# Two-layer attention and mixture-of-experts kernel: where the first layer's gating and the second attention's first projections are placed

## What was changed

Layer 0: the rows of all eight batches are normalized, scaled, transposed and gated during the first four batches of attention, two batches of rows in each. For batches of rows 2 to 7 ScalarE normalizes in place of VectorE. The two halves are routed in batches 2 and 4, spread over the batch, in place of batches 3 and 7. GpSimd scatters all rows after its last scaling. The expm rounds are spread otherwise, and the transposes and the rotation of the expert weights lie within batches 5 to 7. Tiles `w_qkv`, `w_e2T`, `gA`, `gE` and others now share the storage of the second attention's first operands (`qk_first`).

Layer 1: the projections of batch 0 are issued at the end of the dense part and stored by ScalarE. The last batch's normalization, its logits and the routing are done within batch 0 of the attention, one step after each score's maximum. The scatters of its rows start 42 steps (of 128) later.

```diff
-    for bt in range(B):            # GpSimd, layer 0
-        pool.tensor_tensor(xh[...], xn_all[...], rs2[par][...], ALU.mult).then_inc(a_xh, 1)
-        if bt >= 5:
-            for g in range((bt - 5) * TT, (bt - 4) * TT):
-                scatter(g)
...
+            for j in range(2, B):
+                if j + 1 < B:
+                    scales(j + 1)
+                scale_rows(j)
...
+            for h in range(2):
+                pool.wait_ge(a_sl, h + 1)
+                pool.wait_ge(t_zf[h], 16)
+                for g in range(h * NTH, (h + 1) * NTH):
+                    scatter(g)
...
+        ROUNDS = ({1: 0, 8: 1}, {1: 2, 8: 3}, {1: 4, 8: 5}, {1: 6, 8: 7}, {1: 8, 5: 9, 8: 10},
+                  {1: 11, 5: TURNED, 8: SQUARED}, {1: SQUARED + 1, 5: SQUARED + 2, 8: SQUARED + 3},
+                  {1: SQUARED + 4, 3: SQUARED + 5, 5: SQUARED + 6})
+        ROUTES = (2, 4)
...
+                if early:                       # TensorE, batch bt < 4
+                    gate(2 * bt, TT * E0)
+                    gate(2 * bt + 1, 0)
...
+                if not more:                    # last batch
+                    rotate_weights(0)
+                    rotate_weights(1)
...
+            pe.wait_ge(f_h, CT)                 # end of the dense part
+            values_of(psum[0])
+            pair_of(psum[1], 0)
+            pair_of(psum[2], 1)
+            next_T(B - 3)
+            next_scores(B - 3)
+            for g in range(2, 5):
+                pair_of(psum[(g + 1) % NU], g)
+            next_T(B - 2)
+            next_scores(B - 2)
+            for g in range(5, HEADS):
+                pair_of(psum[(g + 1) % NU], g)
...
-            v_part(mixed_bank(0), 0)            # start of the second attention
-            for g in range(HEADS):
-                if g:
-                    pe.wait_ge(mb_free, g)
-                project(mixed_bank(1 + g), g, 0)
...
+        MIXED_FIRST = {**MIXED, 2: (ROWS_T, 0), 5: (LOGITS, 0), 10: (RANKS, 0)}
+        FIRST_SCATTER = SH * 2 + 10
...
+                    if k == 0:                  # ScalarE, after the first exponentials
+                        norm_rows(act, B - 1)
...
+            def route(k):                       # VectorE, after the maximum of score k
+                if k == 0:
+                    shift_rows(dve, B - 1)
+                elif k == 6:
+                    last_logits(use_no[0, 5])
+                elif k in (7, 8):
+                    choose(k - 7)
+                elif k == 11:
+                    counts(use_no[0, 10])
+                elif k in (12, 13, 14):
+                    first_blocks(k - 12)
+                elif k in (15, 16, 17):
+                    slots(k - 15)
+                elif k in (18, 19, 20):
+                    block_experts(k - 18)
```

More of the change, by code:

```diff
@@ L81, in recurrent_d2_kernel @@
         zero = sb("zero", [P, D])
+        qk_first = sb("qk_first", [P, HEADS * T])
+        vt_first = sb("vt_first", [P, 3 * NT * E0])
+        sc3, tie3 = (sb(n, [P, NT, E1]) for n in ("sc3", "tie3"))
+        mm3, mt3 = (sb(n, [P, NT]) for n in ("mm3", "mt3"))
+        ve3, r3, nb3 = (sb(n, [P, TT]) for n in ("ve3", "r3", "nb3"))
+        mv3 = sb("mv3", [P, TT, 2])
         tri = sb("tri", [P, P])
@@ L151, in recurrent_d2_kernel @@
         t_z = sem("t_z")
-        t_zf = sem("t_zf")
+        t_zf = [sem(f"t_zf{i}") for i in range(3)]
         blk = ctx.enter_context(nc.Block())
@@ L206, in _ @@
             sp.dma_start(w_2[:, :, :], W2.rearrange("e (c p) d -> p (e c) d", p=P)).then_inc(ld_late, 16)
[L207 to L210, removed]
+            fill(sp, 1, x_half[1], NBH)
+            fill(sp, 2, x_sorted, NB)
         @blk.gpsimd
@@ L323, in step, with scales @@
                 pool.wait_ge(st_pool, n[0])
[L325 to L330, removed]
-                step(pool.tensor_scalar(ve[:, :], var, EPS, None, ALU.add))
[L332 to L335, removed]
+            def scales(j):
+                mean, var = mv_st[:, j, :, 0], mv_st[:, j, :, 1]
+                tiles = slice(j * TT, (j + 1) * TT)
+                r1, r2, nb = rs1[:, tiles], rs2[:, tiles], nb1[:, tiles]
+                pool.wait_ge(bn_ok, j + 1)
+                if j:
+                    pool.wait_ge(st_ok, j)
+                step(pool.tensor_scalar(ve[:, :], var, EPS, None, ALU.add))
+                pool.tensor_tensor(r1, ve[:, :], half_neg[:, 0:TT], ALU.pow).then_inc(r1_ok, 1)
+                pool.wait_ge(r1_ok, j + 1)
+                if j > 1:
+                    step(pool.tensor_tensor(nb, mean, r1, ALU.mult))
+                    pool.tensor_scalar(nb, nb, -1.0, None, ALU.mult).then_inc(nb_ok, 1)
+                step(pool.tensor_tensor(ve[:, :], r1, r1, ALU.mult))
@@ L359, in _ @@
             scales(0)
-            for bt in range(B):
[L361 to L374, removed]
+            scale_rows(0)
+            pool.memset(zero[:, :], 0.0).then_inc(t_z, 1)
+            scales(1)
+            scale_rows(1)
+            scales(2)
+            pool.memset(ab2_bc[:, D:DX], 0.0).then_inc(aux_ok, 1)
+            for j in range(2, B):
+                if j + 1 < B:
+                    scales(j + 1)
+                scale_rows(j)
+                if j == 2:
                     pool.memset(ones[:, :], 1.0).then_inc(t_cst, 1)
@@ L482, in turn_weights, with rotate_weights, rotate_biases @@
                 mm.then_inc(wt_mm, 1)
+            def rotate_weights(q):
+                pe.wait_ge(r_ev, G - 1 + 2)
+                pe.wait_ge(wt_ev, 3)
+                if q > 1:
+                    pe.wait_ge(w_ok, q - 1)
+                for i in range(3):
+                    mm = pe.matmul(psum[q % 2][:, i * DX:(i + 1) * DX], w_e2T[:, 3 * q + i, :], rotx[:, :],
+                                   start=True, stop=True)
+                mm.then_inc(r_mm, 1)
+            def rotate_biases(q):
+                if q == 0:
+                    pe.wait_ge(wt_ev, 4)
+                for i in range(3):
+                    e = 3 * q + i
+                    mm = pe.matmul(psum[(2, 4)[q]][:, i * DX:(i + 1) * DX], eb2T[:, e:e + 1].broadcast_to([P, P]),
+                                   rotx[:, :], start=True, stop=True)
+                mm.then_inc(r_mm, 1)
             def gate(bt, at):
@@ L498, in ranks, with batch @@
                 mm.then_inc(a_rt, 1)
-            def batch(bt, par, more, rounds):
+            def batch(bt):
+                par, more, early = bt % 2, bt + 1 < B, bt < EARLY
+                rounds = ROUNDS[bt]
                 def after(i):
[L502 to L509, removed]
+                    if i in rounds:
+                        pe.wait_ge(a_xT, bt + 2 if i == 1 or not more else bt + 3)
+                        exp_round(rounds[i])
                 pe.wait_ge(a_xT, bt + 2)
@@ L556, in batch @@
                 scores(2)
[L557 to L560, removed]
+                if early:
+                    turn_xh(2 * bt + 1, 0)
                 turn(1)
                 after(5)
+                if bt == 6:
+                    turn_weights(1, bt)
                 if not more:
-                    turn_weights(0)
+                    turn_weights(3, bt)
                 values(0)
@@ L566, in batch @@
                 scores(3)
+                if bt in ROUTES:
+                    ranks(ROUTES.index(bt))
                 after(7)
-                if not more:
-                    turn_weights(1)
+                if bt == 5:
+                    turn_weights(0, bt)
                 turn(2)
                 values(1)
+                if early and 2 * bt + 2 < B:
+                    turn_xh(2 * bt + 2, 0)
                 after(8)
-                if not more:
-                    turn_weights(2)
@@ L575, in batch @@
                 turn(3)
-                if more:
-                    if bt == B // 2 - 1:
+                if early:
+                    if bt == ROUTES[0]:
                         pe.wait_ge(a_rt_free, 1)
-                    if bt == 0:
-                        gate(0, TT * E0)
-                    gate(bt + 1, 0)
+                    gate(2 * bt, TT * E0)
+                    gate(2 * bt + 1, 0)
                 values(2)
                 after(9)
+                if bt == 6:
+                    turn_weights(2, bt)
@@ L584, in batch @@
                 if not more:
-                    turn_weights(3)
+                    rotate_weights(0)
+                    rotate_weights(1)
                 values(3)
[L588 to L592, removed]
+            for bt in range(B):
+                batch(bt)
             pe.wait_ge(a_p, B * TT + 2)
[L594 to L601, removed]
@@ L602, in _ @@
-            for q in range(2):
-                for i in range(3):
-                    e = 3 * q + i
-                    mm = pe.matmul(psum[2 - q][:, i * DX:(i + 1) * DX], eb2T[:, e:e + 1].broadcast_to([P, P]),
-                                   rotx[:, :], start=True, stop=True)
-                mm.then_inc(r_mm, 1)
```

(199 more changed lines are left out.)

408 lines of the change are left out of this document (209 added, 199 removed).

## The computation

```python
xn = _layernorm(x)                       # x: 8 batches of 512 rows, 128 wide, fp32
s = causal_attention(xn, W, b)           # layer 0: one head of 128
g = silu(xn + mix(abel, nonabel))        # abel: dense 128-512-128; nonabel: top 2 of 6 experts,
x = x + s * g                            #   times four matrix exponentials (expm of 128x128)
xn = _layernorm(x)
s = attention(xn, Mq, Mk, Mv)            # layer 1: 8 heads of 64, softmax over the query axis
g = silu(xn_top1_of_8_experts)           # W1 128x512, relu, W2 512x128
x = x + s * g
```

## The kernel as it stood

| what | value |
|---|---|
| median of 3 runs | 748.44 us (747.85 to 749.85) |
| profiled execution | 754.12 us, span 752.4 us |
| busy PE, DVE, ACT, POOL | 641.5, 514.8, 397.5, 445.5 us |
| chain that ended last | PE 43%, POOL 21%, issue 15%, DVE 12% |
| mean granted TensorE clock | 0.954 of full speed |

### Profiler output for the unedited kernel

One profiled execution on the slowest core, in us unless ns is written; L12 is line 12 of the kernel. 1 busy time (PEld: TensorE's weight loads), 2 busy tenths in 40 slices (PEclk: granted clock), 3 DMA queues, 4 the chain that ended last, 5 costly groups with the idle time before them and its releaser, 6 DMA issues.

```text
span 752.4 us, 19550 instructions
## 1 busy us (share of the span) xinstructions
PE 641.5 (85%) x6221; PEld 453.7 (60%) x6222; DVE 514.8 (68%) x1349; ACT 397.5 (53%) x1102; POOL 445.5 (59%) x651
## 2 busy tenths in 40 slices
PE   4996869588588888895679999998999999999993
PEld 3775657477587666674425555555999844454442
DVE  5787853947776635898488788786444476777784
ACT  2542442234244344775137767775444376777794
POOL 7441798489818879975016666423333167767692
PEclk9998998979999999997599999999999999999997
DMA  9992001126457631110000000000222101111110
GB/s 255 277 306 79 24 30 40 39 70 138 92 100 137 129 78 35 33 25 15 29 4 25 29 23 26 24 2 13 64 69 70 54 23 37 31 30 30 29 44 15
DMA packets 69466, 48.34 MB, mean 64 GB/s; under 512 B 8011, under 2 KB 63750, under 8 KB 69382
## 3 DMA queue, kind: packets, MB, share of 16 engines
q1 hardware_dynamic: 62332, 34.09, 17.4%
q0 software_dynamic: 6144, 12.63, 7.0%
q10 hardware_dynamic: 906, 0.55, 0.3%
HBM read 24.00 MB, written 23.24 MB: 63 GB/s over the span
## 4 chain that ended last, share of the span: by engine, by line
PE 43%; POOL 21%; issue 15%; DVE 12%; ACT 3%; DMA 3%; SPq 1%; DVEq 1%; POOLq 0%; ACTq 0%
PE bank L1657 9%; PE bank L1616 5%; PE bank L1709 5%; PE bank L1718 4%; POOL pool_xy L974 4%; PE bank L1642 4%; POOL vs L1567 3%; PE bank L1043 3%; PE bank L1033 3%; DMA xg<-x_half 2%; POOL x_half L354 2%; POOL spacer L969 2%; POOL xn_all L1546 2%; ACT pb L1777 1%; PE bank L1023 1%
## 5 line engine op out<-in xcount | busy, mean ns | idle before, releaser
L1777 ACT ACTIVATE pb<-bank,nmx 128x512 f32<-128x512 f32 x256 | 173.0, 689 | 67.0 <-DVE nmx L1908 66.6
L1908 DVE TENSOR_REDUCE nmx<-bank 128x2 f32<-128x1024 f32 x128 | 154.8, 1215 | 6.7 <-PE bank L1657 6.0
L1567 POOL TENSOR_TENSOR vs<-vt,rz 128x256 f32<-128x256 f32 x128 | 78.4, 615 | 118.4 <-DVE rz L1884 114.7
L1657 PE MATMUL bank<-qk 64*128 64x512 f32 x512 | 131.4, 623 | 7.8 <-ACT pb L1777 5.6
L1657 PEld LDWEIGHTS bank<-qk 64*128 64x128 f32 x512 | 42.6, 185 | 63.2 <-ACT pb L1777 32.3
L1125 ACT ACTIVATE turns<-bank,cols 128x128 f32<-128x128 f32 x148 | 46.2, 363 | 65.1 <-PE bank L1033 34.7
L1642 PEld LDWEIGHTS bank<-pb,vs 128*32 128x32 f32 x2048 | 54.2, 110 | 38.0 <-issue 22.4
L354 POOL DMA_INDIRECT x_half<-pool_xy,slot x64 | 62.5, 977 | 19.7 <-issue 10.5
L1642 PE MATMUL bank<-pb,vs 128*32 128x128 f32 x2048 | 69.7, 275 | 2.5 <-POOL vs L1567 2.2
L1777 ACT ACTIVATION_READ_ACCUMULATOR pb<-bank,nmx 128x1 f32 x256 | 53.0, 207 | 0.0
L1596 POOL COPY xn_all<-w 128x512 f32 x39 | 23.9, 613 | 47.8 <-PE bank L1709 47.8
(11 more groups left out here) (254 smaller groups left out, 1387.0 us busy)
## 6 DMA issues: line engine op xcount, KB each, us to landing
y_half<-ys SPq DMA_DIRECT2D x74, 64.5 KB
x_half<-zero SPq DMA_DIRECT2D x2, 2368.0 KB, 21.2
xg<-x_half SPq DMA_DIRECT2D x74, 64.0 KB
x_sorted<-zero SPq DMA_DIRECT2D x1, 2496.0 KB, 19.0
xn_all<-x_sorted SPq DMA_DIRECT2D x39, 64.0 KB, 1.8
y_sorted<-xn_all SPq DMA_DIRECT2D x39, 64.0 KB, 1.6
x_all<-in_L_attn_x_dram SPq DMA_DIRECT2D x8, 256.0 KB, 6.2
w<-in_L_ffn_W_dram SPq DMA_DIRECT2D x1, 2048.0 KB, 11.4
```

What stands on the lines that cost most here:

```text
L1567: pool.tensor_tensor(vs[s][:, :, :], vt[bt % 2][:, n // 2 % TT, :, :].rearrange("p j d -> p (j d)") .unsqueeze(1).broadcast_to([P, 2, D]), ...
L1657: mm = pe.matmul(psum[score_banks(k) + ab], qk[bt % 2][half, 1, h, 2 * m:2 * m + 2, :].rearrange("p a k -> p (a k)"), qk[bt % 2][half, 0, ...
L1777: act.activation(pb[s + ab][:, :], psum[score_banks(k) + ab], ACT.Exp, bias=nmx[:, s + ab:s + ab + 1], scale=1.0, accum_out=zz[:, s + ab:s ...
L1908: dve.tensor_reduce(nmx[:, s:s + 2], banks[:, score_banks(k):score_banks(k) + 2, :], AX.X, ALU.max, negate=True).then_inc(n_mx, 1)
```

## A guess before measuring

At both places changed, order was taken to bound the kernel, not an engine's throughput. From 748.4 us, 11 us less in the first place and 12 us less in the second gave 725 us, expected between 709 and 738.

## Measured

The kernel now needs 3.0% less time.

The kernel after takes 725.37 us, the median of four runs (723.1 to 726.02), against 748.14 us of before on the same chip: 22.8 us less. The ratio is 0.9697, 95% interval 0.9664 to 0.9731. Its profiled execution took 725.33 us (span 723.7).

A forecast was written before the change was run, and what follows sets the result against it.

The forecast's parts named there:

- 11 us less from layer 0: First attention and rotation: scaling, early half 1 routing and moved rotation save time, minus 6 us given back for doubled gating.
- 12 us less from layer 1: Dense part's end and second attention: 21 us saved before the first score, minus charges of 5 us and 4 us.
- Rows scaled ahead of the scatters remove 7.5 us of waits: First attention: TensorE waits 7.5 us, three times, for GpSimd scaling rows between scatters; scaling all rows first removes it.
- Half 1's early scatters remove a wait of 4.6 us: Border of the expert halves: routing half 1 in batch 4 lets GpSimd scatter without a break, removing 4.6 us.
- The rotation moved into the last batches brings 5 us: After the first attention: rotation holds TensorE about 9 us; moving most into the last batches removes about 5 us.
- The doubled gating costs 6 us: Early batches of the first attention: they carry twice the gating, to which 6 us are given back.
- Projections in the gap bring 21 us: Dense part's end to second attention's first score: projections there and postponed routing start it at about 365 us, 21 us less.
- The first batch of the second attention costs 5 us more: It takes up postponed work; some 3 us of matmuls and 9 us of VectorE steps don't fit free; charge 5 us.
- the late last scatter: Layer 1: the last scatter leaves with the fourth batch's last step and holds up the first expert block, 4 us.

## Afterwards

### Why the prediction's total was right and its terms were not

The forecast was 725 us, 11 us less from layer 0 and 12 us less from layer 1. The kernel takes 725.37 us, but the parts are others, and that they sum to the forecast is luck. With layer 0's part of the change alone it took 733.64 us where the kernel before took 756.57 us, 22.9 us less by the medians and 20.7 us by the ratio; by the traces everything behind the dense part gained 7.2 us.

The main cause of the gain is in the first attention: the routing of the expert halves, a string of small dependent steps on VectorE, no longer stands in one piece ahead of what a batch itself waits for. With the routing put back in one piece ahead of the maxima of batches 2 and 4, and nothing else changed, the kernel took 739.2 us in place of 731.34 us; those two batches grew by 11.2 us together, and TensorE's waits for the softmax from 6.9 us to 14.7 us (13.2 us in the kernel before). The first expert block started 12.6 us later (2.3 us of that is batch 0's varying length); the change had brought it forward by 14.3 us. Up to that block TensorE was idle for 26.6 us of the first attention before and for 15.7 us after, by the traces, although batches 0 to 2 grew by 11.3 us.

- *Rows scaled ahead of the scatters remove 7.5 us of waits.* The mechanism fits the traces, and the size depends on how it is read. 4.3 us of such waits are left, in early batches. But batch 6, which held the longest of them (4.7 us), fell from 20.7 to 13.4 us in the kernel with the expm rounds of before, more than the wait itself; it also has 13 matmuls fewer there, and a granted clock of 1.00 in place of 0.84. No run changed the scaling alone, so its share of the gain is not shown.
- *Half 1's early scatters remove a wait of 4.6 us.* Wrong. I read the longest wait behind VectorE's transposed rows as scatters still landing, without asking which block waited. It is 4.9 us in the kernel after. It lies before block 29 in the trace of before and before block 21 in that of after, not at block 37, the first of half 1, and it is VectorE's copy of an expert's weights, stretched from 0.28 us to over 5.5 us while GpSimd adds a bias in four instructions (4.91 us). Without those additions the copy's maximum was 0.77 us and the wait was gone. Holding half 1's scatters back by 18 us cost 1.1 us, within the uncertainty.
- *The rotation moved into the last batches brings 5 us.* Wrong as to what does it: with expm and rotation put back, and the rest of the change kept, the kernel took 727.93 us against 731.34 us, and the first expert block started at 138.7 us against 139.4 us. TensorE has to do these matmuls in one batch or in another. The wait of 3.3 us ahead of the rotation was VectorE's routing of half 1, and with that gone the rotation in its old place took 4.1 us without a wait.
- *The doubled gating costs 6 us.* Batches 0 to 2 grew by 11.3 us in the traces (6.2, 2.0 and 3.1 us), with 32 matmuls more and TensorE busy 7.4 us longer. That is not the gating alone: batch 2 also holds the routing of half 0, and batch 0 took 20.9 us in the first trace and 18.3 us in the same kernel's trace on the second chip.
- *Missing from the sum:* the routing. I had it as something that moves (half 1 earlier, so that scatters start earlier), and not as a string that holds the softmax of its batch. The row was in the view of waits that I had read, 13.2 us, the second largest of TensorE, and I passed over it. This is the step that failed most.
- *Projections in the gap bring 21 us.* 18.5 us by the traces: the mechanism was right, and with layer 0's part alone the gap stays at 40.7 us.
- *The first batch of the second attention costs 5 us more, and the late last scatter 4 us.* The four batches grew by 7.8 us, 7.1 us of it in the first (32.5 to 39.6 us), where TensorE is busy 4.9 us longer with 17 matmuls more and idle 2.2 us longer; which steps cause the idle time is open. The wait for the last scatter cost 5.4 us: with one scatter every two steps in place of three every eight, the time from the last score to the first block went from 10.8 us back to 5.4 us, so this wait is shown. The kernel took 723.7 us in place of 731.34 us, which is more than the wait; the trace of that kernel, of its longest execution, shows no gain in all from the dense part's end on (399.2 and 399.5 us).

The terms missed in both directions, so the total is nearer than the reasoning deserved.

Not settled: the 74 expert blocks of layer 0 took 7.7 us less in the first pair of traces (117.6 and 109.9 us). The traced execution of before was 6 us over its median, in a stage that is not known, and the changed kernel took 115.6 us for the same blocks on the second chip. So it is not shown that the change shortened this stage.

### What to carry to other kernels

Small dependent steps on one engine cost what they hold up and not what they take: spread them between the steps that the batch itself waits for, one after each, and move them to a batch with room only after that. A large wait for "the softmax" or "the rows" has to be traced back one engine further, to what that engine did just before. Where work is moved later, look at what starts once its last piece has landed: denser scatters took 5.4 us off that wait.

### What the runs showed of the hardware

A VectorE copy between two SBUF tiles (128x256, fp32) lasts 0.28 to 0.36 us (medians of nine traces) and lasted 4.54 to 5.73 us once in each of the eight traces in which GpSimd runs four additions back to back, 4.91 us in all. In all eight it ended 0.15 to 0.17 us after the last addition; in five it is recorded as starting 0.45 to 0.65 us ahead of the first. The record shows it as busy time of VectorE, and no wait. The Trainium skill says, on the page "SBUF — State Buffer", section "Who interferes with whom", that VectorE's copies can use a port pair that is shared with GpSimd, and that the one that issues second is blocked for the other's whole instruction and not slowed. The trace agrees as to the block; here it lasted until the end of all four instructions of GpSimd.

After TensorE's wait of 5.1 us in batch 3 the mean granted clock of that batch was 0.84 in place of 1.00, and 0.85 in batch 2 with the routing in one piece. So such a wait cost more than its length: batch 3 of before used 1.75 us more of busy TensorE for five matmuls fewer (14.93 and 13.18 us). Behind the wait of 3.29 us the 36 matmuls of the rotation took 5.71 us at 0.71, in place of 4.09 us at 1.00 without the wait.

Two chips differ by about 1% in the same kernel (748.1 and 755.3 us before, 725.4 and 731.3 us after); the ratios of before to after agree (0.9697 and 0.9672). In the two traces of the changed kernel (723.7 and 727.5 us) the largest difference of a stage is in the expert blocks of layer 0 (109.9 and 115.6 us), and batches 1 to 7 of the first attention agree within 0.1 us each.
